# Cross-attention and FFN on one core: plain scores of the next batch ahead of this batch's shifted scores, projections in unbroken runs

## The chip, the core and the metric

The kernel runs on one core of a Trainium2 chip. TensorE (PE) multiplies, VectorE (DVE) and ScalarE (ACT) read its results out of PSUM, GpSimd (POOL) works on SBUF alone, and the queue of SyncE (SP) issues nearly all DMAs. The metric is the time of one execution on the device, in microseconds. Three executions of the kernel before gave 872.15, 872.61 and 872.81 us, a median of 872.61 us.

## What is computed

The reference works on 64 sequences of 128 rows and 256 columns, with 16 heads of 16 dimensions and a hidden width of 1024:

```python
v = (values @ Wv + bv).reshape(N, L, H, D)      # values = keys = ctx
k = (keys @ Wk + bk).reshape(N, L, H, D)
q = (query @ Wq + bq).reshape(N, L, H, D)       # query = layernorm(x)
energy = jnp.einsum('nqhd,nkhd->nhqk', q, k)
energy = jnp.where(mask == 0, -1e+20, energy)
attn = jax.nn.softmax(energy / np.sqrt(D), axis=3)
x = x + (einsum('nhqk,nkhd->nqhd', attn, v) @ Wo + bo)
h = relu(layernorm(x) @ W1 + b1)
x = x + h @ W2 + b2
```

## The kernel before

A group is two sequences (`GB = 2`, 256 rows), so there are 32 groups. Each operand of a projection is split into a top and a bottom part (`_hi`, `_lo`), and each product is made of three passes (`three_passes`, line 780): 12 matmuls of 128x256 for each of q, k, v and o, 48 for the first product of the FFN (four blocks h0 to h3 of 12) and 48 for the second (f, in four quarters of 12: sequence 0 or 1, first or second half of the contraction). That is 144 projection matmuls in a group.

The scores of a sequence are made twice. The plain scores (`plain`, rows 0 to 98 of `k_rows` and `q_rows`) serve to find the maxima (`maxima`, line 640, on VectorE). The maxima are split into three bf16 parts (`maxima_split`), transposed by TensorE (`max_transpose`), copied out (`max_rows_out`) and moved by a DMA of ScalarE's queue into three more rows of `q_rows` (`max_rows_move`). The shifted scores (`shifted`, 102 rows) then come out with the maximum taken off, `exps` turns them into `probs`, and `attend` multiplies these by the values and by ones, which gives numerator and denominator. Both kinds of scores of 8 heads lie in one of two PSUM tiles, `scores[0]` and `scores[1]`. The maxima themselves lie at the beginning of `scores[0]`.

Three PSUM banks A, B and C take all projections and the transposes of the normalised rows (xnT for the queries, x2T for the FFN). The list `FILLS` says in which order a step fills them and whose reading frees each; `bank_free` makes TensorE wait for that.

A step is one pass of `run_step` on each engine. Every call takes a group with a lag: in step k, `g[2]` is group k-2. The orders of the engines are written out by hand, and there are 6 to 8 lags, so that one TensorE step works on up to six groups. The first steps are unrolled with the groups that do not exist left out, the middle is a loop over pairs of steps, the last ones are unrolled again (`over_steps`). TensorE's step before is, in order: the last quarter of f; shifted scores of sequence 0; h0; plain scores of sequence 1, first half; h1; second half; h2; attend 0; v; maxima transpose 1; h3; xnT; o; shifted scores of sequence 1; q; plain scores of the next group's sequence 0; attend 1; two quarters of f; maxima transpose 0; x2T; k; the third quarter of f.

The rows that the scores read are gathered by DMA: q and k are split in three bf16 parts by ScalarE (`queries_top`, `keys_top`) and GpSimd (`query_part`, `key_part`), and SP's `place` (line 288) moves them, 6 DMAs for q and 6 for k in a group, and one for the mask. `rows_free` makes SP wait for the last reading of a buffer, and for the first two groups also for the fill of its spare rows with ones (`k_rows_set` by GpSimd in `set_ones`, `q_rows_set` by VectorE in `set_query_ones`). After the second attend of a group, `pack` (SP) moves numerator and denominator, VectorE takes the reciprocals (line 698), GpSimd multiplies and splits, and `attn_projected` (o) uses it.

## Time and profile before

| | us |
|---|---|
| median of three executions | 872.61 |
| profiled execution, its own time | 872.9 |
| its span, first to last instruction | 871.1 |
| PE busy / PE weight loads busy | 818.5 / 771.4 |
| DVE busy | 635.4 |
| ACT busy | 518.7 |
| POOL busy | 527.8 |

The span is the time from the first to the last instruction; the execution's own time is 1.8 us more. Busy time of an engine is the union of its instructions' times. Matmuls overlap each other in the array, so that the start of one to the start of the next is what it costs, and not its duration. The granted clock is TensorE's, 1.00 for 2.4 GHz and 0.50 for 1.2 GHz; over the whole span it was 0.972 on the mean.

### The profile page before, as it was taken

The page shows a single profiled execution, that of the slowest core. Times are in us where ns is not written, and L with a number is a line of the kernel's source. Part 1 is how long each engine was busy: PE and PEld are TensorE (multiplying, and loading weights), DVE is VectorE, ACT ScalarE, POOL GpSimd, SP SyncE. Part 2 cuts the span into 40 slices and gives each one's busy share as a digit, 9 for nine tenths or more (in the row PEclk, how much of TensorE's full clock was granted, in tenths as well). Part 3 has the DMA queues.
Part 4 walks back from the last instruction along what each step waited for, and adds up shares of the span by engine and source line. Part 5 has one row for each costly group of instructions (what it writes and reads, how often), then busy time and mean ns, then how long its engine had stood idle before and what let it go on. Part 6 is the DMA issues. An engine that isn't in the chain of part 4 may idle for free.

```text
span 871.1 us, 27476 instructions
## 1 busy us (share of the span) xinstructions
PE 818.5 (94%) x9024; PEld 771.4 (89%) x9024; DVE 635.4 (73%) x1163; ACT 518.7 (60%) x967; POOL 527.8 (61%) x685
## 2 busy tenths in 40 slices
PE   3557999999999999999999999999999999999987
PEld 3446899999999999999999999999999999999887
DVE  4337877777887788778878887787788777876642
ACT  4225666666676666666766666666666666665533
POOL 7327767666666775666667756566677665665330
PEclk9578999999999999999999999999999999999999
DMA  5445444434544444445445444444444444433110
GB/s 139 147 137 171 130 131 142 147 114 135 144 128 119 144 145 142 122 123 146 129 117 146 146 141 119 125 147 129 117 146 146 136 121 123 139 105 113 50 50 26
DMA packets 106503, 110.52 MB, mean 127 GB/s; under 512 B 13664, under 2 KB 93408, under 8 KB 106208
## 3 DMA queue, kind: packets, MB, share of 16 engines
q1 hardware_dynamic: 103200, 109.23, 42.8%
q10 hardware_dynamic: 3264, 0.79, 0.4%
q8 instruction: 23, 0.38, 0.2%
q14 instruction: 16, 0.13, 0.1%
HBM read 32.91 MB, written 8.39 MB: 47 GB/s over the span
## 4 chain that ended last, share of the span: by engine, by line
PE 89%; issue 3%; DVE 2%; POOL 2%; ACT 2%; DMA 1%; SPq 1%; POOLq 0%; DVEq 0%; ACTq 0%
PE bank_A L780 31%; PE bank_C L780 17%; PE bank_B L780 16%; PE scores L790 13%; PE attn_ps L824 7%; PE bank_C L834 4%; PE attn_ps L805 1%; DMA q_rows<-max_rows 1%; SPq L288 1%; DVE scores L640 1%; ACT probs L540 0%; POOL k_rows L354 0%; POOL n_var L421 0%; ACT hid_hi L563 0%; DMA k_rows<-mask_parts 0%
## 5 line engine op out<-in xcount | busy, mean ns | idle before, releaser
L640 DVE TENSOR_REDUCE scores<-scores 128x8 f32<-128x1024 f32 x128 | 157.4, 1230 | 32.5 <-PE scores L790 23.4
L540 ACT ACTIVATE probs<-scores 128x1024 f32<-128x1024 f32 x128 | 124.1, 1022 | 57.0 <-PE scores L790 57.0
L780 PE MATMUL bank_A<-w_hi,hid_lo 128*128 128x256 f32 x512 | 148.5, 290 | 1.6 <-DVE hid_lo L671 0.8
L780 PE MATMUL bank_A<-w_lo,hid_hi 128*128 128x256 f32 x512 | 144.5, 282 | 0.0
L780 PE MATMUL bank_A<-w_hi,hid_hi 128*128 128x256 f32 x512 | 144.3, 282 | 0.0
L421 POOL TENSOR_SCALAR c_var<-c_mv 128x2 f32<-128x2 f32 x32 | 6.1, 191 | 192.6 <-DVE c_mv L628 192.6
L698 DVE RECIPROCAL denom<-denom 128x256 f32<-128x256 f32 x64 | 111.2, 1739 | 2.2 <-DMA denom<-attn_raw 2.2
L780 PEld LDWEIGHTS bank_A<-w_hi,hid_lo 128*128 128x128 f32 x512 | 97.1, 190 | 8.3 <-issue 6.1
L780 PEld LDWEIGHTS bank_A<-w_lo,hid_hi 128*128 128x128 f32 x512 | 97.0, 189 | 0.0
L780 PEld LDWEIGHTS bank_A<-w_hi,hid_hi 128*128 128x128 f32 x512 | 96.9, 189 | 0.0
L790 PE MATMUL scores<-k_rows,q_rows 99*128 99x128 bf16 x1024 | 77.6, 226 | 11.6 <-DMA k_rows<-mask_parts 4.2
L555 ACT ACTIVATE bank_B<-bank_B,b_col 128x256 f32<-128x256 f32 x128 | 51.9, 444 | 50.6 <-PE bank_B L780 50.6
L780 PE MATMUL bank_B<-x2T_hi,w_lo 128*128 128x256 f32 x256 | 77.9, 304 | 1.7 <-DVE hid_lo L671 1.7
L790 PEld LDWEIGHTS scores<-k_rows,q_rows 99*128 99x128 bf16 x1024 | 60.1, 100 | 18.1 <-issue 9.1
L824 PE MATMUL attn_ps<-probs,v_ones 128*32 128x128 f32 x2048 | 71.8, 283 | 1.8 <-ACT probs L540 1.8
L790 PE MATMUL scores<-q_rows,k_rows 102*128 102x128 bf16 x1024 | 70.4, 223 | 2.4 <-DMA q_rows<-max_rows 2.4
L780 PE MATMUL bank_B<-x2T_hi,w_hi 128*128 128x256 f32 x256 | 72.5, 283 | 0.0
L780 PE MATMUL bank_B<-x2T_lo,w_hi 128*128 128x256 f32 x256 | 72.4, 283 | 0.0
L548 ACT ACTIVATE attn_raw<-attn_ps 128x512 f32<-128x512 f32 x64 | 38.4, 599 | 53.5 <-PE attn_ps L824 53.5
L690 DVE SCALAR_TENSOR_TENSOR k_rest<-bank_B,bk_col,keep 128x256 f32<-128x256 f32 x64 | 28.0, 478 | 53.6 <-PE bank_B L780 53.6
L528 ACT ACTIVATE max_rows<-attn_ps 48x128 bf16<-48x128 bf16 x64 | 17.3, 270 | 81.2 <-PE attn_ps L805 81.2
L790 PEld LDWEIGHTS scores<-q_rows,k_rows 102*128 102x128 bf16 x1024 | 59.4, 100 | 5.9 <-DMA q_rows<-max_rows 2.8
(118 smaller groups left out, 2607.6 us busy)
## 6 DMA issues: line engine op xcount, KB each, us to landing
q_rows<-q_parts SPq DMA_DIRECT2D x192, 128.0 KB, 2.4
k_rows<-k_parts SPq DMA_DIRECT2D x192, 128.0 KB
x_in<-in_x SPq DMA_DIRECT2D x32, 256.0 KB, 3.2
ctx_in<-in_ctx_t SPq DMA_DIRECT2D x32, 256.0 KB, 3.4
x_res<-in_x SPq DMA_DIRECT2D x32, 256.0 KB, 2.7
numer<-attn_raw SPq DMA_DIRECT2D x32, 256.0 KB, 2.4
denom<-attn_raw SPq DMA_DIRECT2D x32, 256.0 KB, 2.4
out<-x_bias SPq DMA_DIRECT2D x32, 256.0 KB, 2.3
```

The source lines that it names most:

```text
L288: sp.dma_start(rows[g.parity][n:ROWS_PRODUCTS:len(PAIRS), :, :].rearrange("d h t -> d (h t)"), parts[:, part, :, :].rearrange("p a t -> p ...
L528: nc.scalar.activation(max_rows[:, :], max_ps, ACT.Copy).then_inc(max_rows_done, 1)
L540: nc.scalar.activation(probs[:, half * 8:half * 8 + 8, :], scores[half][:, :, :], ACT.Exp, scale=SCORE_SCALE).then_inc(probs_done[half], 1)
L548: nc.scalar.activation(attn_raw[:, :, j * S:(j + 1) * S], attn_ps[:, :, :], ACT.Copy).then_inc(attn_out, 1)
L555: ins = nc.scalar.activation(BANK_OF[f"h{i}"][:, u, :], BANK_OF[f"h{i}"][:, u, :], ACT.Relu, bias=b1_col[:, f:f + 1])
L640: nc.vector.tensor_reduce(minus_max[:, half * 8:half * 8 + 8], scores[half][:, :, :], axis=AX.X, op=ALU.max, negate=True).then_inc(max_don ...
L690: ins = nc.vector.scalar_tensor_tensor(out=k_rest[:, t, :], in0=BANK_OF["k"][:, t, :], scalar=bk_col[:, t:t + 1], in1=keep[:, :], op0=ALU. ...
L698: nc.vector.reciprocal(denom[:, tile, :], denom[:, tile, :]).then_inc(recip_done, 1)
L780: ins = nc.tensor.matmul(out_ap, lhs(a, k), rhs(b, k), start=first and n == 0, stop=last and n == len(runs) - 1)
L790: ins = nc.tensor.matmul(scores[half][:, i, :], a, b, start=True, stop=True)
L824: ins = nc.tensor.matmul(attn_ps[32 * r:32 * r + 32, quad, :], v_ones[g.parity][:, j, h, :, :].rearrange("p d a -> p (d a)"), probs[:, h, ...
L834: ins = nc.tensor.transpose(BANK_OF[name][:, t, j * S:(j + 1) * S], src[:, j, t * P:(t + 1) * P], ident[:, :])
```

## The change

All engines' orders are written anew, one lag is added to TensorE's step, and the three banks are given out in another way. Nothing is computed otherwise. TensorE's new step: x2T; shifted scores of sequence 0 of group k-3; the last two quarters of f (group k-6) and h0; attend 0; plain scores of sequence 0 of group k-2; q, h1, h2 and o; shifted scores of sequence 1; maxima transpose 0; h3 and k; plain scores of sequence 1, first half; attend 1; second half; v and the first two quarters of f; xnT; maxima transpose 1. So between two uses of `scores` for one group's shifted scores lies one use for the next group's plain scores.

The fill of ones is split in two functions, comes two steps earlier on GpSimd and one earlier on VectorE for the first buffer, and the wait for `q_rows_set` is moved from SP to TensorE. SP loads the constants and `wk`, `wv` later, `w2` earlier and `wo` later. Some waits are written with counts that suit the new order (`at_most` keeps them within the number of groups).

```diff
-        FILLS = [("h0", 4, "C", hid_lo_done, 4, 1), ("h1", 4, "B", hid_lo_done, 4, 2), ("h2", 4, "A", hid_lo_done, 4, 3),
-                 ("v", 1, "C", v_done, 1, 1), ("h3", 4, "B", hid_lo_done, 4, 4), ("xnT", 0, "C", xnT_lo_done, 1, 1),
-                 ("o", 3, "A", x2_done, 1, 1), ("q", 0, "C", q_out, 1, 1), ("f", 4, "A", y_done, 1, 1),
-                 ("x2T", 3, "C", x2T_lo_done, 1, 1), ("k", 0, "B", k_out, 1, 1)]
+        FILLS = [("x2T", 5, "A", x2T_lo_done, 1, 1), ("h0", 5, "A", hid_lo_done, 4, 1), ("q", 1, "C", q_out, 1, 1),
+                 ("h1", 5, "B", hid_lo_done, 4, 2), ("h2", 5, "A", hid_lo_done, 4, 3), ("o", 4, "C", x2_done, 1, 1),
+                 ("h3", 5, "B", hid_lo_done, 4, 4), ("k", 1, "C", k_out, 1, 1), ("v", 1, "A", v_done, 1, 1),
+                 ("f", 5, "C", y_done, 1, 1), ("xnT", 0, "B", xnT_lo_done, 1, 1)]
+        EXPS_BEFORE_PLAIN = [[-1, 0], [-1, 0]]
+        MAXIMA_BEFORE_SHIFTED = [[2, 3], [2, 3]]
+        ATTN_BEFORE_MAX = [-1, 0]
+        MAX_BEFORE_ATTN = [2, 3]
...
             def rows_free(g):
                 if g.live:
                     for half in range(2):
                         alone(sp, sp_passed, shifted_mm[half], g.count(GB, -GB))
+
+            def mask_rows(g):
+                if g.live:
                     if g.first(2):
                         sp.wait_ge(k_rows_set, g.at + 1)
-                        sp.wait_ge(q_rows_set, g.at + 1)
-
-            def mask_rows(g):
-                if g.live:
                     alone(sp, sp_passed, mask_parts_done, g.count(1, 1))
...
             def plain(g, j, half):
                 if g.live:
                     if j == 0 and half == 0:
+                        if g.first(2):
+                            pe.wait_ge(q_rows_set, g.at + 1)
                         until(pe, q_rows_in[g.parity], g.half(96, 96))
                         until(pe, k_rows_in[g.parity], g.half(112, 112))
-                    until(pe, probs_done[half], g.count(GB, j))
+                    until(pe, probs_done[half], g.at_most(GB, EXPS_BEFORE_PLAIN[half][j]))
...
+                        until(pe, max_split, g.at_most(4 * GB, 4 * MAXIMA_BEFORE_SHIFTED[0][j]))
+                    else:
+                        until(pe, max_done[1], g.at_most(GB, MAXIMA_BEFORE_SHIFTED[1][j]))
...
             def run_step(st):
-                g = [st.group(lag) for lag in range(6)]
-                second_product(g[5], st, 1, 1)
-                shifted(g[2], 0, 0)
-                shifted(g[2], 0, 1)
-                first_product(g[4], st, 0)
+                g = [st.group(lag) for lag in range(7)]
+                ffn_norm_transposed(g[5], st)
+                shifted(g[3], 0, 0)
+                shifted(g[3], 0, 1)
+                second_product(g[6], st, 1, 0)
+                second_product(g[6], st, 1, 1)
+                first_product(g[5], st, 0)
+                attend(g[3], 0)
+                plain(g[2], 0, 0)
+                plain(g[2], 0, 1)
+                queries(g[1], st)
+                first_product(g[5], st, 1)
+                first_product(g[5], st, 2)
+                attn_projected(g[4], st)
+                shifted(g[3], 1, 0)
+                shifted(g[3], 1, 1)
+                max_transpose(g[2], 0)
+                first_product(g[5], st, 3)
+                keys(g[1], st)
                 plain(g[2], 1, 0)
...
+                attend(g[3], 1)
                 plain(g[2], 1, 1)
...
                 values(g[1], st)
...
+                second_product(g[5], st, 0, 0)
+                second_product(g[5], st, 0, 1)
+                query_norm_transposed(g[0], st)
                 max_transpose(g[2], 1)
...
-            over_steps(pe, 5, run_step)
+            over_steps(pe, 6, run_step)
```

VectorE's new step, in the order of its calls: both maxima of sequence 0 and their split; the bottom part of h1; the queries' statistics; residual; the FFN's statistics; masks; the bottom of h2; `keys_out`; maxima of sequence 1, first half; the bottom of h3; second half and split; `values_out`; the bottoms of xnT and x2T; both reciprocals; `output`; the bottom of h0.

## Rows read from the trace of the kernel before

**Rows 1.** Busy time by stage; columns: stretch, length, busy of each engine (instructions), granted clock, DMA.

```profile
0.00:117.60 117.60, 76.92 (x727) 69.23 (x728) 66.56 (x131) 50.96 (x87) 69.86 (x92) 0.81 0.49 144
117.60:791.70 674.10, 672.99 (x7617) 637.77 (x7615) 529.58 (x969) 429.86 (x808) 433.74 (x564) 1.00 0.45 132
791.70:871.10 79.40, 68.59 (x688) 64.44 (x685) 39.30 (x65) 37.92 (x72) 24.17 (x31) 0.97 0.17 54
```

**Rows 2.** Order of time on TensorE, one steady step: start, duration, instruction, count.

```profile
434.15 0.39 PE L780 MATMUL bank_A<-w_hi,hid_lo 128*128 128x256 f32 x1
...
437.20 0.24 PE L805 MATMUL attn_ps<-ident_bf,max_parts 128*48 128x128 bf16 x1
...
437.78 0.36 PE L780 MATMUL bank_B<-ctx_hi,wk_lo 128*128 128x256 f32 x1
...
442.15 1.07 PE L790 MATMUL scores<-q_rows,k_rows 102*128 102x128 bf16 x16
443.03 0.36 PE L780 MATMUL bank_C<-x2T_hi,w_lo 128*128 128x256 f32 x1
...
444.53 0.62 PE L790 MATMUL scores<-k_rows,q_rows 99*128 99x128 bf16 x8
444.96 0.36 PE L780 MATMUL bank_B<-x2T_hi,w_lo 128*128 128x256 f32 x1
...
448.51 1.08 PE L824 MATMUL attn_ps<-probs,v_ones 128*32 128x128 f32 x32
449.53 0.38 PE L780 MATMUL bank_C<-wv_hi,ctx_lo 128*128 128x256 f32 x1
...
451.13 0.24 PE L805 MATMUL attn_ps<-ident_bf,max_parts 128*48 128x128 bf16 x1
451.29 0.39 PE L780 MATMUL bank_B<-x2T_hi,w_lo 128*128 128x256 f32 x1
...
453.18 0.36 PE L780 MATMUL bank_A<-wo_hi,attn_lo 128*128 128x256 f32 x1
...
454.63 1.07 PE L790 MATMUL scores<-q_rows,k_rows 102*128 102x128 bf16 x16
455.51 0.37 PE L780 MATMUL bank_C<-xnT_hi,wq_lo 128*128 128x256 f32 x1
...
457.02 1.07 PE L790 MATMUL scores<-k_rows,q_rows 99*128 99x128 bf16 x16
458.02 1.08 PE L824 MATMUL attn_ps<-probs,v_ones 128*32 128x128 f32 x32
459.03 0.39 PE L780 MATMUL bank_A<-w_hi,hid_lo 128*128 128x256 f32 x1
```

**Rows 3.** Order of time on TensorE, the first steps: score blocks.

```profile
30.72 1.87 PE L790 MATMUL scores<-k_rows,q_rows 99*128 99x128 bf16 x16 [4.21 <-DMA k_rows<-mask_parts]
...
38.27 1.93 PE L790 MATMUL scores<-q_rows,k_rows 102*128 102x128 bf16 x16
...
61.13 1.64 PE L790 MATMUL scores<-k_rows,q_rows 99*128 99x128 bf16 x16 [3.46 <-issue]
...
68.94 1.07 PE L790 MATMUL scores<-q_rows,k_rows 102*128 102x128 bf16 x16 [1.61 <-DMA q_rows<-max_rows]
```

**Rows 4.** Chain of work that ended last, first steps: start, duration, what.

```profile
48.49 1.81 POOL k_rows L354
```

**Rows 5.** VectorE's instruction groups, 400 to 699 us: busy total, mean ns of one.

```profile
L640 DVE TENSOR_REDUCE scores<-scores 128x8 f32<-128x1024 f32 x48 | 59.0, 1230 | 3.8
L698 DVE RECIPROCAL denom<-denom 128x256 f32<-128x256 f32 x24 | 41.8, 1740 | 0.0
L671 DVE TENSOR_TENSOR hid_lo<-bank_B,hid_hi 128x512 fp32r<-128x512 f32 x24 | 16.6, 691 | 0.5
L677 DVE TENSOR_SCALAR keep<-mask_in 128x256 f32<-128x256 int32 x12 | 14.9, 1243 | 0.2
```

**Rows 6.** ScalarE's instruction groups, 400 to 699 us, same columns.

```profile
L555 ACT ACTIVATE bank_B<-bank_B,b_col 128x256 f32<-128x256 f32 x48 | 19.5, 443 | 18.8 <-PE bank_B L780 18.8
```

More of the change, by code:

```diff
@@ L46, in count, with at_most @@
         return self.pair * (2 * per) + (per * self.at + done)
+    def at_most(self, per, done):
+        if self.in_loop:
+            return self.count(per, done)
+        return min(self.count(per, done), per * GROUPS)
     def half(self, per, done, before=0):
@@ L446, in run_step @@
                 if st.k == 0 and not st.in_loop:
-                    set_ones(0)
+                    set_key_ones(0)
+                    set_value_ones(0)
+                query_part(g[2], 2)
+                ffn_deviation(g[5])
+                output_bias(g[5])
                 key_part(g[2], 0)
-                query_part(g[2], 2)
                 key_part(g[2], 1)
+                key_part(g[2], 2)
+                query_deviation(g[0])
+                context_top(g[1])
+                context_bottom(g[1])
+                if st.k == 1 and not st.in_loop:
+                    pool.wait_ge(ctx_lo_done, 1)
+                    set_value_ones(1)
+                    pool.wait_ge(ctx_lo_done, 1)
+                    set_key_ones(1)
                 attn_normalised(g[4])
@@ L587, in run_step @@
+                exps(g[3], 0, 1)
+                hidden(g[5], 0)
+                hidden_top(g[5], 0)
+                if st.k == 2 and not st.in_loop:
+                    weights_hi("w2")
+                attn_evac(g[3], 0)
                 if st.k == 0 and not st.in_loop:
                     weights_hi("wq")
+                if st.k == 1 and not st.in_loop:
                     weights_hi("wk")
-                ffn_norm_top(g[4])
+                max_rows_move(g[3], 1)
                 query_norm(g[0])
-                keys_top(g[1])
@@ L593, in run_step @@
-                exps(g[2], 0, 0)
-                if st.k == 1 and not st.in_loop:
-                    weights_hi("wo")
-                exps(g[2], 0, 1)
-                hidden(g[4], 0)
-                hidden_top(g[4], 0)
-                hidden(g[4], 1)
-                hidden_top(g[4], 1)
-                hidden(g[4], 2)
-                attn_evac(g[2], 0)
+                queries_out(g[1])
+                hidden(g[5], 1)
+                hidden_top(g[5], 1)
+                queries_top(g[1])
@@ L803, in max_transpose @@
                     alone(pe, pe_passed, max_split, g.count(4 * GB, 4 * j + 4))
-                    alone(pe, pe_passed, attn_out, g.count(GB, j))
+                    alone(pe, pe_passed, attn_out, g.at_most(GB, ATTN_BEFORE_MAX[j]))
+                    if g.first() and j == 1:
+                        pe.wait_ge(max_rows_done, 1)
                     nc.tensor.transpose(max_ps, max_parts[:, :, :].rearrange("p a h -> p (a h)"),
@@ L811, in shifted @@
                         until(pe, max_rows_in, g.count(16 * GB, 16 * (j + 1)))
-                    until(pe, max_done[half], g.count(GB, j + 1))
+                        until(pe, max_split, g.at_most(4 * GB, 4 * MAXIMA_BEFORE_SHIFTED[0][j]))
+                    else:
+                        until(pe, max_done[1], g.at_most(GB, MAXIMA_BEFORE_SHIFTED[1][j]))
                     score_rows(g, j, half, ROWS_MAX, shifted_mm)
@@ L816, in attend @@
                 if g.live:
-                    until(pe, max_rows_done, g.count(GB, j + 1))
+                    until(pe, max_rows_done, g.at_most(GB, MAX_BEFORE_ATTN[j]))
                     for half in range(2):
```

150 lines of the change are left out of this document (61 added, 89 removed).

## The prediction, made blind

> **What bounds the kernel now.** I read the busy time by stage first [rows 1]. The stages are cut where the shifted scores of a step begin, at steps 5 and 32. In the middle stage, 27 steps in 674.10 us, TensorE is busy for 672.99 us at a granted clock of 1.00; VectorE has 529.58 us in it and the others less. A step takes 674.10/27 = 24.97 us, and no engine's idle time can be taken out of it: only fewer microseconds of TensorE make it shorter. The first stage (117.6 us, granted clock 0.81, TensorE idle for 40.7 us) and the last one (79.4 us, idle for 10.8 us) are bound by chains over several engines. So I ask three questions: what the new order costs TensorE in a full step, whether the others can follow it, and what the longer pipeline does at both ends.
>
> **1. The full step on TensorE.** A busy TensorE isn't a TensorE at its best, so I take the order of time and cost each block by the distance between starts [rows 2]. One step reads, from 434.15 to 459.03: two quarters of f 3.05 us; maxima transpose and x2T 0.58; k and a half of f, 36 matmuls without a break, 4.37; eight-plus-eight shifted scores 0.88; h0 1.50; eight plain scores 0.43; h1, again plain scores, h2 together 3.55; attend 1.02; v 1.60; maxima transpose 0.16; h3 and xnT 1.89; o 1.45; scores 0.88; q 1.51; sixteen scores ahead of attend 1.00; attend 1.01. That is 24.88 us.
>
> Inside a run 24 more matmuls cost 4.37 - 1.50 = 2.87 us, 0.1196 us each. The 144 projections at that price are 17.22 us. The nine blocks in which they stand now take 18.13 us (24.88 less the scores, attends and transposes, xnT taken at 0.36). The difference, 0.91 us, is the price of nine entries and exits: 0.07 us for a block between scores (h0: 1.50 - 1.435), 0.17 to 0.18 for one with an attend or a maxima transpose on a side (v: 1.60 - 1.435; f: 3.05 - 2.87), 0.25 for h1 and h2 together. The new order has four runs: last quarters of f with h0 (between scores and attend, 0.12 to 0.18), q h1 h2 o (between scores, 0.07), h3 k (0.10), v with f (0.10): 0.42 us. Saved: 0.5 us a step.
>
> The other blocks don't get cheaper. Sixteen scores cost 0.88 ahead of a projection and 1.00 ahead of an attend [rows 2]; that 0.12 goes, and comes back at the eight scores that now stand ahead of attend 1, with some 0.1 at the scores ahead of the maxima transpose. An attend followed by scores isn't in the trace; I take the 1.01 that it costs ahead of a projection, its nearest row; between 0.9 and 1.1 both times it is worth -0.2 to +0.2. I take 24.97 less 0.55, where the half tenth stands for the short waits on a maxima DMA, which now has four blocks or more of cover instead of h3, xnT and o: **24.4 us a step**, bounds 24.2 and 24.9.
>
> The Trainium skill (TensorE: Matmul & The Clock Gate, Back-to-back issue gap) speaks against this part: it has the spacing of a stream of weight loads and matmuls set by these two alone, pipelined through a reorder window, with no price for a change of kind; by it the step would stay at 24.97. The trace has 0.91 us at the nine borders, so I follow the trace and keep the page's case as a rival.
>
> **2. Do the others follow?** With the new order, and the block costs of part 1, from t = 0 at x2T: shifted scores end at 1.3, h0 at 5.7, attend 0 at 6.8, plain scores at 7.6, q 9.1, h1 10.6, h2 12, o 13.4, scores 14.3, h3 16.1, k 17.5, attend 1 at 19, plain scores 19.4, v 21, f 23.8, xnT 24.2. ScalarE finds each input early: its exponentials end at 3.9, attend 0 starts at 5.7; those of sequence 1 end at some 16.7, attend 1 starts at 18. GpSimd's order closes with several us to spare. The key rows of the next group are all landed near 4.3 of the next step and wanted at 6.8. The narrow place is VectorE, because x2T now takes bank A after v, and so waits for `values_out`, behind which x2T, the shifted scores and the whole step on TensorE queue. The loop is: x2T to the end of h1 on TensorE, 10.6; ScalarE's relu and copy of h1, some 2.0 (two of 0.443 [rows 6], one copy and the gaps); then nearly all of VectorE's list up to `values_out`. VectorE has 529.58/27 = 19.6 us in a step; outside this stretch lie both reciprocals (3.48), two maxima (2.46) and four passes over 512 columns (2.76) [rows 5], so 10.9 are inside. Sum 23.5 us, against 24.4: it fits by 0.9, out of which the gaps between dependent instructions must be paid. I cost it at nothing; if that cover is gone, each further tenth in the chain costs a tenth in every step.
>
> In that chain `keep` takes 1.243 us [rows 5], and it may take less: in the new order it starts just as GpSimd is released by the same statistics. The Trainium skill (SBUF — State Buffer, SBUF: two separate sides) states that an instruction of VectorE in its two-port mode, as `keep` may be, and one of GpSimd lock each other out for a whole instruction. That would make the chain shorter by up to 0.9 us where the lock is free, or leave it as it is; the forecast needs neither.
>
> **3. The first steps.** Now the plain scores of group 0 run at 30.72, the shifted ones at 38.27, but the plain scores of group 1 only at 61.13 [rows 3]. Between lies the fill of the second buffer's spare rows, which GpSimd starts at 48.49 [rows 4], behind the third context; SP's queue stood still until it was done, and moved 13 DMAs of rows after it. The change fills that buffer in step 1, and waits for it only at the mask's rows. Group 1's rows then depend on group 0's k and q alone. I put plain scores of group 0 at 27 to 30, the new order's first shifted scores (now behind q, k, second plain scores and v of the next group) at 40, and the plain scores of group 1 at 45.
>
> From there a step that isn't full lasts as long as the chain from plain scores over maxima, transpose, k, key rows and their DMAs to the next plain scores. The trace has it without the hold: from the shifted scores of group 1 at 68.94 [rows 3] to those of group 3 at 117.6 [rows 1] are two steps of 24.3, in which TensorE is partly at half clock (granted 0.81 over the stage [rows 1]) and two large weight splits lie. The chain by its parts is 18 to 20 us at full clock. The new kernel needs three such steps from 40 until the shifted scores of group 3, the last of them nearly full: at 18, 19 and 23 us it is 100, at 24.3 each 113. I take 105, bounds 98 and 113: **12.6 us less** than 117.6, with the same work done by then, up to one group's x2T and a quarter of f.
>
> **4. The end.** TensorE's loop has one lag more, so from step 6 there are 26 full steps and then six that empty the pipeline. The work left at step 32 is larger by about one group: 79.4 [rows 1] + 24.4 - three or four times 0.5 for the blocks saved = 102. The stalls are of the same kind as now (10.8 us idle); in the last but two steps o waits for the reciprocals, then x2T for the statistics. I take 100.5, bounds 98 and 105.
>
> **Sum.** 105 + 26 x 24.4 (634.4) + 100.5 = 839.9 us of span. The profiled execution had 1.8 us around its span (872.9 and 871.1) and lies 0.3 us above the median of 872.61. So 841.7, less 0.3: **841 us**.
>
> **The rivals.**
> *A: borders are free or the loop over VectorE eats them.* The step stays between 24.7 and 24.97: for it, the mere 0.9 us that remain in the VectorE loop; against it, 0.17 us at v and 0.07 at h0. The sum is 105 + 26 x 24.97 (649.2) + 102 + 1.5 = 857.7, at 24.7 it is 849. The page's rule on spacing would be one way to the 24.97.
> *B: the first steps don't gain.* The hold by `k_rows_set` goes, and the constants, `wk` and the 1 MB of `w2` that now stand earlier in SP's queue, or the large splits in ScalarE's and VectorE's orders, take its place; shifted scores of group 3 at 113 to 117. Then 849 to 854.
> *C, slower than before: the loop over VectorE is longer than a step.* If the reading of v is late, x2T is late, and with it h0, h1 and their bottoms, on which VectorE waits in order: the delay comes back in every step. My 10.9 is a difference of sums; the loop decides from 24.4 on, and makes the kernel slower from 24.4 + 31/26 = 25.6, that is 2.1 us more than I count. With all of VectorE's work except the reciprocals and two maxima inside (13.7 instead of 10.9) the loop is 26.3, and the time 105 + 26 x 26.3 + 102 + 1.5 = 892. Against it stands that the four other passes are in the order after `values_out`.
> *D: the change doesn't do what it says*, since waits keep the runs broken or a count holds a step: 870 to 875.
>
> **Chances.** Forecast, 832 to 848: 0.60. Better still, below 832 (chains of 18 us, a step of 24.2): 0.06. A: 0.16. B: 0.10. C: 0.05. D: 0.03. The range goes from 830 to 858, which takes in A and B. What can be told from no change is about 0.2%, 1.7 us: faster 0.93, same 0.02, slower 0.05.
>
> **What would show it.** In the changed profile: TensorE's starts must show runs of 24 to 48 projections at 0.12 us without a gap, and a step of 24.4 us between equal blocks; x2T must not wait for `values_out`. Plain scores of group 1 must start near 45 and nothing may wait for the fill by GpSimd after 30 us. The shifted scores of group 3 should begin near 105. Wrong would be: a granted clock below 1.00 in full steps, attends ahead of scores that cost over 1.2 us, or waits for VectorE at bank A.

## The result, and the profile after

The changed kernel takes 849.68 us, the median of four executions (847.21 to 849.83), beside 872.57 us for the kernel before. The ratio is 0.9733, with an interval from 0.9718 to 0.9749: 23 us or 2.7% less. The forecast was 841 us; it was 8.7 us too low. Its range of 830 to 858 us held the time; the narrower 832 to 848, which had a chance of 0.60, did not.

The profiled execution took 849.77 us, its span 848.0 us, and the granted clock over the span was 0.986 (0.972 before). TensorE is busy for 808.9 us, VectorE for 609.7, ScalarE for 514.4 and GpSimd for 530.3.

First the busy time by stage of the changed kernel, with the columns of [rows 1]. The cuts lie again where the shifted scores of a step begin, now at steps 6 and 32. They are the starts that the chain of work gives, here as in [rows 1]; in the order of time on TensorE the same instruction begins 0.16 to 0.18 us earlier (107.89 instead of 108.05 in this kernel, 117.42 instead of 117.60 before). Starts of score blocks below are all taken from the order of time.

```profile
0.00:108.05 108.05, 75.90 (x735) 69.10 (x736) 71.77 (x142) 51.65 (x87) 73.24 (x101) 0.89 0.56 164
108.05:750.42 642.37, 642.37 (x7336) 612.80 (x7333) 482.62 (x933) 410.30 (x780) 422.89 (x543) 1.00 0.47 135
750.42:848.00 97.58, 90.60 (x961) 86.49 (x957) 55.30 (x90) 52.41 (x100) 34.19 (x42) 1.00 0.21 65
```

The middle stage is 26 steps in 642.37 us, 24.71 us each, and TensorE is busy in all of it. The first stage ends 9.6 us earlier than in [rows 1], although the pipeline is one lag longer, at a granted clock of 0.89 instead of 0.81. The last one is 18.2 us longer; it empties one lag more and idles for 7.0 us, against 10.8 before. The difference of the spans comes out of three terms: -9.6 for the first stage; 26 steps at 0.26 us less, -6.8; one full step fewer (24.97) against 18.2 us more at the end, -6.8. The sum is -23.1.

Next the order of time on TensorE in one full step of the changed kernel (start, duration, instruction, partitions x elements, count), the counterpart of [rows 2]. It shows the first matmul of each run and everything that is not a projection.

```profile
429.07 1.06 PE L806 MATMUL scores<-q_rows,k_rows 102*128 102x128 bf16 x16
429.94 0.37 PE L796 MATMUL bank_C<-w_hi,hid_lo 128*128 128x256 f32 x1
...
434.39 1.08 PE L846 MATMUL attn_ps<-probs,v_ones 128*32 128x128 f32 x32
435.40 1.07 PE L806 MATMUL scores<-k_rows,q_rows 99*128 99x128 bf16 x16
436.28 0.36 PE L796 MATMUL bank_C<-xnT_hi,wq_lo 128*128 128x256 f32 x1
...
442.07 1.07 PE L806 MATMUL scores<-q_rows,k_rows 102*128 102x128 bf16 x16
443.06 0.24 PE L825 MATMUL attn_ps<-ident_bf,max_parts 128*48 128x128 bf16 x1
443.23 0.39 PE L796 MATMUL bank_B<-x2T_hi,w_lo 128*128 128x256 f32 x1
...
446.20 0.62 PE L806 MATMUL scores<-k_rows,q_rows 99*128 99x128 bf16 x8
446.75 1.08 PE L846 MATMUL attn_ps<-probs,v_ones 128*32 128x128 f32 x32
447.77 0.62 PE L806 MATMUL scores<-k_rows,q_rows 99*128 99x128 bf16 x8
448.20 0.37 PE L796 MATMUL bank_A<-wv_hi,ctx_lo 128*128 128x256 f32 x1
...
452.59 0.60 PE L856 MATMUL bank_B<-ident,xn 128*128 128x128 f32 x4
453.12 0.24 PE L825 MATMUL attn_ps<-ident_bf,max_parts 128*48 128x128 bf16 x1
453.29 0.66 PE L856 MATMUL bank_A<-ident,x2n 128*128 128x128 f32 x4
453.78 1.06 PE L806 MATMUL scores<-q_rows,k_rows 102*128 102x128 bf16 x16
```

Start to start, the step from 429.07 to 453.78 reads: shifted scores 0.87 us; two quarters of f with h0 4.45; attend 0 1.01; plain scores 0.88; q h1 h2 o 5.79; shifted scores 0.99; maxima transpose 0.17; h3 and k 2.97; eight plain scores 0.55; attend 1 1.02; eight plain scores 0.43; v with two quarters of f 4.39; xnT 0.53; maxima transpose 0.17; x2T 0.49. That is 24.71 us, with no gap. The four runs with the 144 projections take 17.60 us, the rest 7.11.

The first score blocks of the changed kernel, in the same view, answer to [rows 3].

```profile
28.73 1.86 PE L806 MATMUL scores<-k_rows,q_rows 99*128 99x128 bf16 x16 [1.73 <-DMA k_rows<-mask_parts]
...
42.86 1.07 PE L806 MATMUL scores<-q_rows,k_rows 102*128 102x128 bf16 x16
...
47.92 1.89 PE L806 MATMUL scores<-k_rows,q_rows 99*128 99x128 bf16 x16
...
107.89 1.06 PE L806 MATMUL scores<-q_rows,k_rows 102*128 102x128 bf16 x16
```

The plain scores of group 0 begin at 28.73 (30.72 before), the first shifted scores at 42.86, and the plain scores of group 1 at 47.92, where they began at 61.13 before. The last line is the shifted scores of group 3, with which the full steps begin.

The waits of TensorE in the last stage (engine, line and what it waited for: us in total, times, longest) hold nothing large. There are 3.6 us in all, nearly all of them for the bottoms of h; the other 3.3 us of TensorE's idle time lie behind its last matmul.

```profile
PE bank_A L796 <- DVE hid_lo L688: 1.7, 2, 0.8
PE bank_C L796 <- DVE hid_lo L688: 1.7, 2, 0.8
```

VectorE, in order of time, in the same full step:

```profile
445.59 0.29 DVE L694 TENSOR_SCALAR keep<-mask_in 128x256 f32<-128x256 int32 x1
...
451.57 0.76 DVE L724 TENSOR_TENSOR v_ones<-bank_A,bv_row 128x256 f32<-128x256 f32 x2
```

`keep` takes 0.29 us here, where it took 1.243 us in [rows 5]. `values_out`, which is two instructions, begins at 451.57 and ends at 452.33, and x2T at 453.29 has bank A with 0.96 us to spare.

### The profile page after: what moved, and what is told of

Read it like the earlier page. It is cut to its first block, busy times and chain, and to the rows that moved or that the text cites. A ratio compares the mean times of both kernels' runs of the same rounds, so it can differ in the third digit from the quotient of the medians.

```text
span 848.0 us, 27503 instructions
## 1 busy us (share of the span) xinstructions
PE 808.9 (95%) x9024; PEld 768.4 (91%) x9024; DVE 609.7 (72%) x1163; ACT 514.4 (61%) x967; POOL 530.3 (63%) x685
## 4 chain that ended last, share of the span: by engine, by line
PE 92%; DVE 2%; ACT 2%; issue 2%; DVEq 0%; ACTq 0%
PE bank_C L796 38%; PE bank_A L796 16%; PE scores L806 14%; PE bank_B L796 11%; PE attn_ps L846 8%; PE bank_A L856 2%; PE bank_B L856 2%; PE attn_ps L825 1%; DVE scores L657 1%; ACT probs L556 1%; ACT w_hi L489 0%; ACT hid_hi L579 0%; DVE hid_lo L688 0%; DVE w_lo L637 0%; DVE k_rest L707 0%
## 5 line engine op out<-in xcount | busy, mean ns | idle before, releaser
L657 DVE TENSOR_REDUCE scores<-scores 128x8 f32<-128x1024 f32 x128 | 157.0, 1227 | 10.8 <-PE scores L806 6.3
L796 PE MATMUL bank_C<-w_hi,hid_lo 128*128 128x256 f32 x512 | 147.7, 288 | 1.7 <-DVE hid_lo L688 1.7
L796 PE MATMUL bank_C<-w_lo,hid_hi 128*128 128x256 f32 x512 | 145.0, 283 | 0.0
L796 PE MATMUL bank_C<-w_hi,hid_hi 128*128 128x256 f32 x512 | 144.1, 282 | 0.0
L571 ACT ACTIVATE bank_A<-bank_A,b_col 128x256 f32<-128x256 f32 x128 | 51.7, 443 | 84.1 <-PE bank_A L796 84.1
L796 PEld LDWEIGHTS bank_C<-w_hi,hid_lo 128*128 128x128 f32 x512 | 96.4, 188 | 2.3 <-DVE hid_lo L688 2.1
L796 PEld LDWEIGHTS bank_C<-w_hi,hid_hi 128*128 128x128 f32 x512 | 96.8, 189 | 0.0
L796 PEld LDWEIGHTS bank_C<-w_lo,hid_hi 128*128 128x128 f32 x512 | 96.7, 189 | 0.0
L688 DVE TENSOR_TENSOR hid_lo<-bank_A,hid_hi 128x512 fp32r<-128x512 f32 x64 | 43.5, 680 | 50.4 <-ACT hid_hi L579 50.4
L796 PE MATMUL bank_A<-x2T_hi,w_lo 128*128 128x256 f32 x256 | 72.4, 283 | 2.3 <-DVE hid_lo L688 1.7
L796 PE MATMUL bank_A<-x2T_lo,w_hi 128*128 128x256 f32 x256 | 71.9, 281 | 0.0
```

The source lines that it names most:

```text
L571: ins = nc.scalar.activation(BANK_OF[f"h{i}"][:, u, :], BANK_OF[f"h{i}"][:, u, :], ACT.Relu, bias=b1_col[:, f:f + 1])
L657: nc.vector.tensor_reduce(minus_max[:, half * 8:half * 8 + 8], scores[half][:, :, :], axis=AX.X, op=ALU.max, negate=True).then_inc(max_don ...
L688: nc.vector.tensor_tensor(hid_lo[:, 2 * i:2 * i + 2, :], BANK_OF[f"h{i}"][:, :, :], hid_hi[:, 2 * i:2 * i + 2, :].bitcast(fp32), ALU.subtr ...
L796: ins = nc.tensor.matmul(out_ap, lhs(a, k), rhs(b, k), start=first and n == 0, stop=last and n == len(runs) - 1)
```

## The experiments

Two theories stood at the start. The first: a full step is a sum over TensorE's blocks, the borders of the projection runs were priced rightly, and the 0.3 us by which the step is longer than forecast lie in the transposes and small blocks. Its rival: the loop over VectorE and bank A sets the 24.71, or is just at its edge. For the first stage the question was what gave the 9.6 us: the earlier fill or the new order, and what kept it from the 12.6 that were forecast. "Step" below is always the distance between x2T starts, averaged over 12 full steps. It is 24.93 us in the kernel before, and 24.71 in the changed kernel and in each kernel whose full step is left as it is, whereas whole times of one kernel spread over 1 to 4 us. So small effects on the full step are read from the step, and not from the medians.

Starts in the first stage are less sure, since each kernel has one trace. In the changed kernel and the six kernels of experiments 1, 2, 4 and 5, which leave the fills and the weights alone, the plain scores of group 1 begin at 47.60 to 48.69 us, but the shifted scores of group 3 at 106.03 to 109.61; the kernel with one added reduction on VectorE has them 1.8 us earlier than the changed kernel. A difference of 2 or 3 us at group 3 is therefore not clear of this spread unless it lies outside the range.

**1. Three borders put back.** Three of the four runs are cut by a score block each.

```diff
 # TensorE's order
-shifted(g[3], 0, 1); second_product(g[6], st, 1, 0)
+second_product(g[6], st, 1, 0); shifted(g[3], 0, 1)
-plain(g[2], 0, 1); queries(g[1], st)
+queries(g[1], st); plain(g[2], 0, 1)
-shifted(g[3], 1, 1); max_transpose(g[2], 0); first_product(g[5], st, 3)
+max_transpose(g[2], 0); first_product(g[5], st, 3); shifted(g[3], 1, 1)
```

> The changed kernel with three more borders between scores and projections: the second half of the shifted scores of sequence 0 goes in between the last quarters of f (before them the first half), the second half of the plain scores of sequence 0 goes behind q, and the second half of the shifted scores of sequence 1 goes in between h3 and k. Nothing else is changed; no engine should come late by it. Theory (each entry into a run of projections costs 0.07 us and more): the full step rises from 24.71 by 3 x 0.07 = 0.2 to 24.9 us, the time by some 5 us to 855. Rival (borders are free, the gain per step had another source): 24.71, 849.7. If a wait appears, the step rises by more than 0.3 and an engine is named as releaser.

Measured: 859.45 us (857.91 to 859.76), ratio 0.9854 (0.9829 to 0.9879). The step is 24.93 us, 0.22 more, and TensorE waits for nothing in it. One of the borders in the order of time of this kernel:

```profile
438.29 0.62 PE L806 MATMUL scores<-k_rows,q_rows 99*128 99x128 bf16 x8
438.72 0.37 PE L796 MATMUL bank_C<-xnT_hi,wq_lo 128*128 128x256 f32 x1
...
440.25 0.62 PE L806 MATMUL scores<-k_rows,q_rows 99*128 99x128 bf16 x8
```

Eight scores, q, eight scores: q costs 1.53 us from start to start, where 12 matmuls inside a run cost 1.44 (2.87 for 24, as worked out from [rows 2]). Three added borders at 0.07 to 0.09 are the 0.22. This one change of order, with all other work left in place, takes the whole gain of the full step away again (24.93, as in the kernel before). The profiled span is 8.1 us longer: 5.9 in the 26 full steps, 2.4 in the last stage, 0.2 less in the first.

**2. The maxima transpose beside the scores.** Before the run, the only reading of the missing 0.3 us was that the two transposes are dearer where they stand around a small bf16 block.

```diff
 # TensorE's order, at the border of two steps
 query_norm_transposed(g[0], st)
-max_transpose(g[2], 1)
 ffn_norm_transposed(g[5], st)          # next step
+max_transpose(g[3], 1)
 shifted(g[3], 0, 0)
```

> The changed kernel with one edit: the maxima transpose of sequence 1 is moved from between xnT and x2T to between x2T and the shifted scores. Theory: a border costs by what stands on its two sides, and the transposes of f32 data ahead of bf16 work are the part that grew (xnT 0.53 us ahead of a maxima transpose, 0.36 ahead of f32 work; x2T 0.49 ahead of scores, 0.41 ahead of a projection). Then xnT falls to 0.36, x2T stays near 0.5, the maxima transpose ahead of scores costs 0.16 or less, and the full step falls from 24.71 to 24.52 us, the whole by 5 us to 845. Rival (the length of xnT comes from its place behind f, or the work itself costs that): xnT stays at 0.53, the step at 24.71, the time at 849.7.

Measured: 848.71 us (846.36 to 850.17); the step is 24.66 and not 24.52. The order of time of this kernel at that place:

```profile
429.05 0.60 PE L856 MATMUL bank_B<-ident,xn 128*128 128x128 f32 x4
429.49 0.60 PE L856 MATMUL bank_A<-ident,x2n 128*128 128x128 f32 x4
430.02 0.24 PE L825 MATMUL attn_ps<-ident_bf,max_parts 128*48 128x128 bf16 x1
430.19 1.07 PE L806 MATMUL scores<-q_rows,k_rows 102*128 102x128 bf16 x16
```

xnT ahead of x2T costs 0.44 us, and x2T ahead of the maxima transpose 0.53. So what makes a transpose dear is mainly what follows: behind a projection, xnT costs 0.36 us ahead of a projection (the kernel before), 0.44 ahead of x2T and 0.53 ahead of the maxima transpose, because the block behind it starts late. What stands before it matters less: ahead of a projection, a transpose costs 0.36 behind a projection and 0.41 behind the maxima transpose (both in the kernel before), and 0.35 behind another transpose (experiment 3). Moving the small transpose only handed the 0.53 from xnT to x2T. The theory had the right place and the wrong size.

**3. Both transposes ahead of projections.** The same question again, with the transposes placed where an f32 projection follows.

```diff
-FILLS = [("x2T", ...), ("h0", ...), ..., ("f", ...), ("xnT", 0, "B", ...)]
+FILLS = [("xnT", 1, "B", ...), ("x2T", ...), ("h0", ...), ..., ("f", ...)]
 # TensorE's order
-query_norm_transposed(g[0], st)                     # end of the step
 max_transpose(g[2], 1)
 # next step
-ffn_norm_transposed(g[5], st)
 shifted(g[3], 0, 0); shifted(g[3], 0, 1)
+query_norm_transposed(g[1], st)
+ffn_norm_transposed(g[5], st)
```

`output` also comes between VectorE's two reciprocals.

> The changed kernel with both transposes moved behind the shifted scores of sequence 0, so that xnT and x2T stand together and a projection (the last quarters of f) follows; the maxima transpose then stands between f and the shifted scores, and VectorE takes output between the two reciprocals, so that q finds bank C free. Theory (what follows a transpose sets what it costs: 0.41 us ahead of a projection, 0.44 ahead of the other transpose, 0.49 to 0.53 ahead of bf16 work): xnT 0.44 and x2T 0.41 instead of 0.53 and 0.49, f ahead of a maxima transpose 0.08 dearer: the step falls by 0.1 from 24.71 to 24.6, the time by 3 us to 847. Rival (a transpose costs the same wherever it stands, as the last move of the maxima transpose suggests, which gave 0.05): 24.7 or more, 849.7. If ScalarE or VectorE is late, the step grows and names the releaser.

Measured: 850.71 us (849.62 to 853.20). The step is 24.61 us, as expected:

```profile
429.80 0.24 PE L825 MATMUL attn_ps<-ident_bf,max_parts 128*48 128x128 bf16 x1
429.97 1.07 PE L806 MATMUL scores<-q_rows,k_rows 102*128 102x128 bf16 x16
430.87 0.61 PE L856 MATMUL bank_B<-ident,xn 128*128 128x128 f32 x4
431.32 0.60 PE L856 MATMUL bank_A<-ident,x2n 128*128 128x128 f32 x4
431.67 0.37 PE L796 MATMUL bank_C<-w_hi,hid_lo 128*128 128x256 f32 x1
```

xnT takes 0.45 and x2T, now ahead of the projection, 0.35. Together with the 0.17 of the maxima transpose that is 0.97 us instead of 1.19. Of these 0.22 us, 0.12 are lost at the other neighbours: the last run now ends at a maxima transpose (0.09 more) and the scores cost 0.90 instead of 0.87. And the kernel as a whole isn't faster, because both ends pay. The plain scores of group 1 and the shifted scores of group 3 in this kernel:

```profile
50.69 1.89 PE L806 MATMUL scores<-k_rows,q_rows 99*128 99x128 bf16 x16
```

```profile
110.00 1.07 PE L806 MATMUL scores<-q_rows,k_rows 102*128 102x128 bf16 x16
```

They come 2.8 and 2.1 us later than in the changed kernel. The first of the two is clear of the spread between traces, the second (110.00, with 109.61 as the latest of the others) only just. In the first steps xnT of the next group now stands behind the shifted scores, and q and k of that group behind xnT; that this is the reason is argued. The last stage, from the shifted scores of step 32 to the end, is 1.8 us longer too (99.6 instead of 97.7). The span adds up: 2.1 more, 2.4 less in 26 steps, 1.8 more make the 1.5 by which it is longer. An order that is better for the full step can be worse for the steps that aren't full.

**4. More work for VectorE.** One, two or three reductions over 512 columns, about 0.62 us each, are added inside the FFN's statistics, ahead of their second half (`c_mv`) and of the masks; their results go unused.

```diff
 # VectorE, statistics of the FFN
 nc.vector.bn_stats(stats[:, j, :], src[:, j, :]).then_inc(bn, 1)
+if src is x2:
+    for r in range(n):     # n = 1, 2, 3
+        nc.vector.tensor_reduce(spare[:, 2 * r:2 * r + GB], x2[:, :, :], axis=AX.X, op=ALU.max)
```

> The changed kernel with one instruction more on VectorE in each step, a reduction over 512 columns of x2 into a spare tile (some 0.65 us) between the FFN's statistics. It stands in the chain from h1 over values_out to x2T. Theory: this chain has about 0.9 us of slack (values_out ends near 452.3, x2T starts at 453.3), so that the step stays at 24.71 and the time at 849.7 +- 1. Rival (VectorE already sets the step): the step rises by 0.65 us, the time by 17.

> The changed kernel with two more reductions on VectorE (1.24 us) in the chain from h1 to x2T. With one (0.62) the step was 24.73, with three (1.85) 25.06, which puts the slack at 1.5 us. By that the step is 24.71 to 24.75 here. If the cost were proportional to the added work once it exceeds 0.9 us, as I had it, the step would be 25.05.

> The same with three such instructions, some 1.95 us. Theory (slack of 0.9 us, then every tenth counts in every step): the step rises by 1.0 to 25.7 us, the time by 26 x 1.0 = 27 to 877, above the kernel before, with x2T waiting for values_out. Rival (the loop doesn't close, VectorE has 24.7 - 18.6 = 6 us free and takes it from its idle time): 849.7 or some 3 us more.

Measured: with one, 849.32 us and a step of 24.73; with two, 850.86 us in one execution and a step of 24.73; with three, 861.99 us (861.46 to 862.37) and a step of 25.06. The waits of TensorE with three more, from 200 to 700 us:

```profile
PE bank_A L860 <- DVE v_ones L728: 3.9, 10, 0.4
```

x2T now waits for `values_out` as rival C had it, ten times for 0.4 us in 20 steps; in the ten others it begins some 0.2 us later behind the maxima transpose than in the changed kernel, and the steps alternate between 24.91 and 25.21. Nothing like it is in the trace of the changed kernel, so that the loop over VectorE doesn't set its 24.71 us. The three reductions cost less than was expected, 0.35 us a step instead of 1.0. The order of time on VectorE says why:

```profile
449.17 0.75 DVE L643 BATCH_NORM_STATS2 c_stats<-x 128x6 f32<-128x256 f32 x2 [0.26 <-DVE x L739]
449.84 1.85 DVE L646 TENSOR_REDUCE spare<-x 128x2 f32<-128x512 f32 x3
...
452.80 0.85 DVE L711 SCALAR_TENSOR_TENSOR k_rest<-bank_C,bk_col,keep 128x256 f32<-128x256 f32 x2
```

The reductions take 1.85 us, but the `k_rest` behind them begins only 1.29 us later in the step (counted from x2T's start) than in the changed kernel. The wait of 0.26 us ahead of `c_stats` is the same in both kernels. From the start of `c_stats` to that of `c_mv` it is 1.54 us more and not 1.85: the 0.15 us in which VectorE stood still there are filled, and the reductions begin before the instruction ahead has ended. From `c_mv` to `k_rest` the same instructions follow each other 0.28 us faster; why, no run shows. With one reduction `k_rest` comes 0.1 us later, with two 0.5 to 0.7, and `values_out` then still ends 0.3 to 0.5 us ahead of x2T. 1.29 less the slack of 0.96 is 0.33, about the 0.35 measured.

**5. `keep` beside GpSimd.** The masks come ahead of the FFN's statistics on VectorE, at a time when GpSimd works.

```diff
 # VectorE's order
 residual(g[5])
-ffn_statistics(g[5])
 masks(g[2])
+ffn_statistics(g[5])
```

> The changed kernel with masks moved ahead of the FFN's statistics on VectorE, to a place where GpSimd splits q (444.0 to 445.1 us in the step that ends at 453.8). Theory (keep and a GpSimd instruction lock each other out): keep, 0.29 us in the changed kernel's full steps and 1.24 in the kernel before, rises to 1.1 to 1.3 us and ends with GpSimd's instruction; the step stays at 24.71, since 0.9 us of slack pays for it. Rival (keep is short for another reason, its input or its place in VectorE's queue): 0.29.

Measured: 848.00 us in one execution, and a step of 24.71. `keep` takes 0.28 us in one parity of the steps and 1.19 us in the other. VectorE, and under it GpSimd, in a step of the second parity (order of time):

```profile
442.25 1.19 DVE L694 TENSOR_SCALAR keep<-mask_in 128x256 f32<-128x256 int32 x1
```

```profile
442.11 1.17 POOL L397 TENSOR_TENSOR q_parts<-q_rest,q_parts 128x512 bf16<-128x512 f32 x1 [0.18 <-POOL q_parts L394]
```

`keep` begins at 442.25, after GpSimd's multiplication over 512 columns at 442.11, and ends at 443.44, just after that one's end at 443.28. In the other parity `keep` (417.38) begins 0.03 us ahead of GpSimd's multiplication, and it is VectorE's next instruction, `mask_parts` on 3 partitions, that is long:

```profile
417.58 1.26 DVE L696 TENSOR_SCALAR mask_parts<-mask_in,masked_part 3x256 bf16<-3x256 int32 x1
```

```profile
417.41 1.29 POOL L397 TENSOR_TENSOR q_parts<-q_rest,q_parts 128x512 bf16<-128x512 f32 x1 [0.18 <-POOL q_parts L394]
```

It takes 1.26 us instead of 0.34 and ends at 418.84, again just after GpSimd's end at 418.70. So in both parities an instruction of VectorE that begins while GpSimd's multiplication runs lasts until that one is done. The other way round little shows: with `keep` ahead, GpSimd's instruction takes 1.29 instead of 1.17 us. The Trainium skill (SBUF — State Buffer, SBUF: two separate sides) states of VectorE's two-port mode that whichever of the two engines' instructions starts first has the shared pair of ports for its whole length; where GpSimd is first the trace agrees, with 1.19 against 0.28 us for the same instruction. No run shows in which mode `keep` works. The longer instruction is paid out of the slack (`values_out` ends 0.57 us ahead of x2T in the step shown, instead of 0.96) and costs no time.

**6. What the fill is worth.** Once the changed kernel with the late fill, once the kernel before with the early one.

```diff
 # GpSimd, changed kernel ("late")
-if st.k == 1 and not st.in_loop:
-    pool.wait_ge(ctx_lo_done, 1)
+if st.k == 3 and not st.in_loop:
+    pool.wait_ge(ctx_lo_done, 3)
     set_value_ones(1)
     ...
 # GpSimd, kernel before ("early")
-if st.k == 3 and not st.in_loop:
-    pool.wait_ge(ctx_lo_done, 3)
+if st.k == 1 and not st.in_loop:
+    pool.wait_ge(ctx_lo_done, 1)
     set_ones(1)
```

> The changed kernel with the fills of the second buffers' spare rows and values put back to GpSimd's step 3, as in the kernel before. Theory (the hold at the mask's rows of group 1 was what the kernel before lost in its first steps): the plain scores of group 1, which start at 47.92 us now, start later than 60, and all that follows with them: 10 to 15 us more, 860 to 865. Rival (the first steps are set by rows, weights and the clock, and the fill hides): 849.7 to 852.

> The kernel before with one edit: both fills of the second buffers come in GpSimd's step 1, behind the first context, instead of step 3. Theory: its plain scores of group 1 start near 48 us instead of 61.13 and the time falls by 10 to 13 us to 860 to 863. Rival (in the old order group 1's rows come late for another reason, q_rows_set or the maxima): 870 to 873.

Measured: the changed kernel with the late fill takes 853.23 us (851.96 to 853.87), 3.5 more. Its chain of work that ended last (start, duration, what) shows the fill and the DMA that waited for it, and its order of time the plain scores of group 1 behind them:

```profile
46.32 1.81 POOL k_rows L365
48.15 2.81 DMA k_rows<-mask_parts
```

```profile
51.25 1.86 PE L806 MATMUL scores<-k_rows,q_rows 99*128 99x128 bf16 x16 [4.26 <-DMA k_rows<-mask_parts]
```

These start 3.3 us later than in the changed kernel, and the shifted scores of group 3 2.2 us later, at 110.08. The kernel before with the early fill takes 865.24 us (862.42 to 866.10) beside 871.33, ratio 0.9916 (0.9884 to 0.9948), so 6.1 less; its shifted scores of group 3:

```profile
110.89 1.07 PE L790 MATMUL scores<-q_rows,k_rows 102*128 102x128 bf16 x16
```

They begin at 110.89 instead of 117.42, and its step is 24.92. So the fill alone is worth 6 to 7 us in the old order, and only 2 to 3.5 in the new one. The 9.5 us of the first stage can't be divided between the two: taken from the old order, the fill gives 6.5 and the new order the remaining 3; taken from the new one, the fill gives 2.2 and the order 7.3. Each does part of what the other would do. The granted clock of the first stage rises along with it, from 0.81 to 0.86 with the early fill in the old order and to 0.88 with the late fill in the new one; no run holds it fixed. Both expectations put the hold too high: they took all of the stretch from the fill to the scores as its price, and a part of the chain evidently runs beside it.

**7. The splits of `w2`.** In the chain of work that ended last, the changed kernel has at its first plain scores:

```profile
27.53 1.91 ACT w_hi L489
...
29.47 2.29 DVE w_lo L637
31.76 1.15 DVE scores L657
```

The scores of 28.73 are there to be reduced, but VectorE first splits `w2` until 31.76, and waits for ScalarE's part of the same split. In the kernel before the split stood later (steps 4 and 5). One kernel moves both halves of the split to step 4; another does this and also loads `wk` right behind `wq`.

```diff
 # ScalarE's and VectorE's orders
-if st.k == 2 and not st.in_loop:
+if st.k == 4 and not st.in_loop:
     weights_hi("w2")       # VectorE: weights_lo("w2"), behind output
 # SP, second kernel only
-load_weights("wq")         # step 0; wk in step 2
+load_weights("wq", "wk")
```

> The changed kernel with only the split of w2 moved from step 2 to step 4; wk is loaded where the change loads it. With both edits the shifted scores of group 3 came at 105.3 us instead of 107.9 and the time fell to 847.1. If the split of w2 is the cause, this run has them at 105 to 106 and 847 to 848; if the late wk is, 107.9 and 849.7. I expect the larger part from w2, since the first maxima waited 3 us for its bottom part, and wk's delay of 4 us to be half hidden by the rows of q.

> The changed kernel with wk loaded right behind wq, ahead of the constants, and the split of w2 (ScalarE 1.9 us, VectorE 2.3 us) moved from step 2 to step 4. Theory: these two are what made the shifted scores of group 3 come at 108 us and not at 105: wk_hi waited until 13.5 us (6.0 in the kernel before), and the first maxima stood behind w2_lo until 31.7, 3 us after the scores. The time falls by 3 to 6 us to 844 to 847. Rival (the first steps are set by the rows' DMAs and TensorE's half clock): less than 1 us.

Measured: with the split alone 847.75 us (846.79 to 848.79), with both 847.11 us (844.99 to 847.70). The shifted scores of group 3 begin 2.8 us earlier with the split alone:

```profile
105.11 1.06 PE L806 MATMUL scores<-q_rows,k_rows 102*128 102x128 bf16 x16
```

With `wk` moved too they begin at 105.34, which is no different: what gain there is, the split gives. (The earlier `wk` does bring the plain scores of group 1 forward, to 44.44 from 46.48 us, but at group 3 nothing is left of it.) Both starts lie below the 106.03 to 109.61 of the seven like kernels named above, so there very likely is a gain, but its size is known only to within that spread: 2.8 us in this pair of traces, 0.9 to 4.5 against the others. The step stays at 24.71. The medians are 1.9 and 2.6 us below the changed kernel's, with ranges that overlap, and aren't told apart from each other.

**8. Both together.** Experiment 3 with the second kernel of experiment 7, to see whether one version takes both gains.

> Both edits together: the transposes behind the shifted scores, and the order of the weights (wk behind wq, split of w2 in step 4). If they add up: a step of 24.6 us, shifted scores of group 3 near 105 us, 844 to 845 us, against 849.7 of the changed kernel and 872.5 of the kernel before. If the transposes give nothing, 847.

Measured: 847.88 us, the median of five (847.24 to 851.05). The step is 24.61, but the shifted scores of group 3 begin at 107.59, since xnT stands late in the first steps here as well. Beside the kernel with the later split and `wk`, 26 steps give 2.4 us, the first stage takes 2.2 back and the last one 2.0. The version with the later split alone is as fast and needs no other order.

## Why the prediction was right or wrong

The forecast was 105 + 26 x 24.4 + 100.5 = 839.9 us of span; measured were 108.05 + 26 x 24.71 + 97.58 = 848.0. The terms are off by +3.0, +8.0 and -2.9.

**The full step** is where the forecast was wrong. The projections came out right: 17.60 us measured, 17.64 by the forecast, so the 0.5 us saved at the borders are there, and experiment 1 shows their price once more by putting three back. The attend ahead of scores, taken at 1.01 from its nearest row, measured 1.01; sixteen scores ahead of a maxima transpose 0.99, as taken. What failed is the step from 24.97 to 24.4, which takes off 0.55 for borders and stalls and gives the other blocks no change. Those blocks take 7.11 us and took 6.75. Of these 0.36 us, 0.10 are the scores': the forecast named "some 0.1 at the scores ahead of the maxima transpose" and left it out of the sum. The mis-sized term is the transposes: xnT was taken at its old 0.36, when it stood ahead of a projection, and is 0.53 ahead of the maxima transpose; x2T went from 0.41 to 0.49, now ahead of scores. That is 0.25 us a step, 6.5 us in 26; the 0.10 of the scores are another 2.6. The twentieth of a microsecond taken off for stalls was rather too little: the step laid out in [rows 2] is 24.88 us, 0.09 below the stage's mean of 24.97, and in the changed kernel both are 24.71. So 24.97 - 0.09 - 0.53 at the borders + 0.36 at the other blocks is 24.71. The method of part 1, a block's price by its two neighbours, was used on projections and scores, and not on the two transposes that the new order moved.

**Rival A** gave 849 us for a step of 24.7, close to what came, but neither of its two mechanisms is at work. (By the terms written beside it, 102 + 1.5 for the end, that step gives 850.7; 849 needs the forecast's own 100.5.) The borders aren't free (experiment 1), and the loop over VectorE costs nothing (experiment 4). With it falls the page's case that was kept as part of this rival, the Trainium skill's rule (TensorE: Matmul & The Clock Gate, Back-to-back issue gap) that has no price for a change of kind: the trace has 0.07 us for each border put back.

**The others follow**, as forecast. The slack at `values_out` was put at 0.9 us and is 0.96. It is partly luck: at a step of 24.71 the loop is 23.75 us, against 23.5 in the sum, although `keep` is 0.95 us shorter. So the sum left out some 1.2 us, by an estimate from these three numbers the gaps between dependent instructions. Had `keep` stayed long at its place, the slack would by the same estimate have been next to nothing; no run took that, and in experiment 5, where a long `keep` stands elsewhere, it cost only 0.4 us of slack. Rival C needed 2.1 us more and was far off; experiment 4 shows the mechanism to be real somewhere between 1.24 and 1.85 us of added work.

**The first stage** ended at 108 and not at 105. Of its parts, the three steps from the first shifted scores to those of group 3 take 65.0 us, as in the value taken (40 to 105); the start, 42.86 instead of 40, is what is late, and the plain scores of group 1 are late with it, at 47.92 instead of 45. The plain scores of group 0 came inside the forecast, at 28.73; the maxima behind them waited for the `w2` split. Moving that split alone brings the start of group 3 forward by 2.8 us (experiment 7). That is one element of rival B, "the large splits in ScalarE's and VectorE's orders", at 2.8 us where that rival had 8 to 12. `wk`, which it also named (its load stands later in SP's queue and not earlier, at 6.04 us instead of 1.73), costs nothing that is left at group 3; the constants weren't tried alone. The first stage differs by up to 3.6 us between traces of like kernels, so that the 3 us by which it missed are not much more than this. The hold by the fill was read rightly as a hold, but it was not worth the distance between the scores that was read off [rows 3] (experiment 6).

**The last stage** was 2.9 us shorter than taken and inside its bounds. Its work was forecast well; TensorE idles for 7.0 us instead of 10.8, and the granted clock is 1.00 where it was 0.97 [rows 1]. The forecast carried the old stalls over, and it said that o waits there for the reciprocals. The waits of TensorE in the last stage of the kernel before hold no such wait. The largest, beside 2.5 us for the bottoms of h, are for the exponentials:

```profile
PE attn_ps L824 <- ACT probs L540: 1.8, 1, 1.8
PE scores L790 <- ACT probs L540: 1.0, 2, 0.8
```

Of these 2.8 us the changed kernel has 0.3 left, and the 2.2 us that went in three single waits, for `attn_raw`, the residual x and x2n are gone. No run took the added lag alone, so whether the lag or the new order removed them stays open.

Rival D fell: the starts show unbroken runs of 24 to 48 projections, and no full step has a wait on TensorE.

## What to carry to other kernels

Where one engine is busy all the time, cost every block from start to start together with both its neighbours, and do this for each block that the change moves, small transposes too; here a sum that priced only the large blocks erred by 0.31 us a step, and the change is worth 0.26. Beside the full step, walk through the first steps with the same order, because a one-time split in front of the first dependent work can delay everything behind it, and an order that is best for the full step may lengthen them. Compare the first steps over more than one trace before a difference of a few microseconds there is believed. When an in-order engine has a slack, count the gaps between its dependent instructions in it, and bracket the slack by adding known work until the step moves.

## What the runs showed of the hardware

- What a four-matmul f32 transpose costs TensorE depends on its successor: 0.35 to 0.41 us ahead of an f32 projection, 0.44 to 0.45 ahead of another transpose, 0.49 ahead of the bf16 scores, 0.53 ahead of the small bf16 transpose. The scores show the same: sixteen cost 0.87 to 0.90 ahead of an f32 block and 0.99 ahead of a maxima transpose.
- One instruction of VectorE over 256 columns takes 0.28 us alone and 1.19 us when a GpSimd instruction of 1.17 us has begun just before it; another, on 3 partitions, takes 0.34 and 1.26 us. With VectorE's instruction first, GpSimd's takes 1.29 instead of 1.17 us.
- 1.85 us of added work lengthened a chain of dependent instructions on VectorE by 1.29 us only, and 0.62 us of such work by 0.1.
